# Folding a depthwise convolution into the input projection of a Mamba block inside a fused language-model tower

### What is the reference?

```python
h = h + expert_layer(_layernorm(h))            # one expert per sequence, picked by a gate
x = _layernorm(h)                              # [4, 512, 128]
xz = jnp.einsum('bld,de->ble', x, W_in)        # W_in [128, 512]
xi, z = jnp.split(xz, 2, axis=-1)              # [4, 512, 256] each
# depthwise causal convolution over time, 4 taps per channel
xc = conv_general_dilated(swapaxes(xi, 1, 2), conv_w[:, None, :], window_strides=(1,),
                          padding=[(3, 0)], feature_group_count=256)
xc = jax.nn.silu(xc + conv_b[None, :, None])
dbl = xc @ W_xproj                             # dt, B and C of the scan
dt = softplus(dbl[..., :8] @ W_dt + b_dt)
h_t = h_(t-1) * exp(dt_t * A) + dt_t * x_t * B_t ;  y_t = h_t . C_t     # scan over time
y = (y + xc * D) * silu(z)
out = layernorm(y @ W_out + x) * gamma + beta
```

### What does the change do?

The four taps of the convolution are multiplied into four copies of the `xi` half of `W_in` (`wconv`), made once. GpSimd lays `conv_w` out on diagonals (`taps`, 128 x 1024 f32), two matmuls with a matrix of ones spread them over all partitions, and VectorE multiplies them with `win_sb`. `expand b` then runs, for each of the two `xi` halves, four matmuls into one PSUM bank, the moving operand shifted by 0, 1, 2 and 3 tokens, and as before one matmul for each `z` half: ten f32 matmuls where there were four. ScalarE takes silu with the convolution's bias straight from PSUM. The copy of `xi`, the VectorE convolution, its padding memset and the `smooth` pieces go. `d_diag` is made in the new piece `fold 0`. A spacer tile keeps the tiles behind at their addresses.

```diff
--- before.py
+++ after.py
@@ -101,16 +101,15 @@
 
 
 
-    last = [["gate 0"], [], [], [], ["pick 0"], [], [],
+    last = [["gate 0"], [], [], [], ["pick 0"], ["fold 0"], [],
             ["select 0", "select 1", "update 0", "update 1"],
             ["renorm 0", "expand 0", "renorm 1"], [], [],
-            ["conv 0 0", "gate 1", "expand 1", "conv 0 1", "smooth 0", "pick 1", "conv 1 0", "select 2", "select 3",
-             "update 2", "update 3", "renorm 2", "renorm 3", "expand 2", "conv 1 1", "smooth 1", "expand 3", "conv 2 0",
-             "conv 2 1", "conv 3 0", "conv 3 1"]]
+            ["gate 1", "expand 1", "pick 1", "select 2", "select 3",
+             "update 2", "update 3", "renorm 2", "renorm 3", "expand 2", "expand 3"]]
     for now, more in zip(out[UNITS + LAG - 1:], last):
         for piece in more:
-            kind, k, *half = piece.split()
-            now.append((kind, int(k), int(half[0]) if half else 0))
+            kind, k = piece.split()
+            now.append((kind, int(k), 0))
     return out
 
 
@@ -233,7 +232,10 @@
         sel_mem = sb("sel_mem", [P, 4, B * D], F32, mam)
         w_sel, b_sel = (sel_mem[:, k:k + 2].rearrange("p k (b d) -> p k b d", d=D) for k in (0, 2))
         c_rest = sel_mem[:].rearrange("p k e -> p (k e)").rearrange("p (b n) -> p b n", n=N)
-        xi = sb("xi", [P, NH, B, N + DC - 1], F32, mam)
+        taps = sb("taps", [P, DC, NH, P], F32, mam)
+        wconv = sb("wconv", [P, DC, DI], F32, mam)
+        c_mid = sb("c_mid", [P, B, N], BF16, mam)
+        sb("gap", [P, 1056], F32, mam)
         sz = sb("sz", [P, NH, T], F32, mam)
         xc = sb("xc", [P, NH, T], F32, mam)
         dt = sb("dt", [P, NH, T], F32, mam)
@@ -241,7 +243,6 @@
         dbl_mem = sb("dbl_mem", [P, 2, SPAN], F32, mam)
         dbl = dbl_mem[0:32].rearrange("p k n -> p (k n)")
         c_stack = sb("c_stack", [P, T], BF16, mam)
-        c_mid = sb("c_mid", [P, B, N], BF16, mam)
         a_neg = sb("a_neg", [P, NH, DS], F32, mam)
         d_diag = sb("d_diag", [P, NH, P], F32, mam)
         decay = sb("decay", [P, 4, SPAN], F32, mam)
@@ -249,7 +250,6 @@
         state = sb("state", [P, 2, SPAN], F32, mam)
         read_out = sb("read_out", [P, 4, SPAN], F32, mam)
 
-        conv = [a.rearrange("p k (j n) -> p k j n", n=N) for a in (read_out[:, 0:2], state[:])]
         b_mem = sb("b_mem", [P, 2, SPAN], F32, mam)
 
         b_row = (b_mem[:, 0, :], b_mem[:, 1, :], dbl_mem[:, 0, :], dbl_mem[:, 1, :])
@@ -354,8 +354,8 @@
             sem(n) for n in ("gate_full", "gate_exp", "gate_diag", "gate_rows", "gate_off", "sel_done", "y0_full"))
         bias_in = [sem(f"bias_in{b}") for b in range(B)]
         turned3, xT3_done = sem("turned3"), sem("xT3_done")
-        pads_set, xz_full, xi_done, z_done = sem("pads_set"), sem("xz_full"), sem("xi_done"), sem("z_done")
-        conv_done, xc_done = sem("conv_done"), sem("xc_done")
+        xz_full, z_done, xc_done = sem("xz_full"), sem("z_done"), sem("xc_done")
+        taps_done, taps_spread, wconv_done = sem("taps_done"), sem("taps_spread"), sem("wconv_done")
         beta_added = sem("beta_added")
         c_rest_done, c_mid_done = sem("c_rest_done"), sem("c_mid_done")
         late_mid_done, late_c_done = sem("late_mid_done"), sem("late_c_done")
@@ -548,9 +548,17 @@
                 for kind, k, _ in now:
                     if kind in ("project", "update"):
                         root(k)
-                    if kind == "update" and k == 0:
-
-                        pool.memset(xi[:, :, :, 0:DC - 1], 0.0).then_inc(pads_set, 1)
+                    if kind == "gate" and k == 0:
+
+                        pool.wait_ge(mamba_in, 16 * 12)
+                        pool.wait_ge(parts_done, B)
+                        pool.wait_ge(parts_out[2], 16)
+                        pool.wait_ge(parts_out[3], 16)
+                        nc.gpsimd.tensor_tensor(
+                            taps[:].rearrange("p k h c -> p h k c"),
+                            id_f[:].rearrange("p (x y c) -> p x y c", x=1, y=1).to_broadcast([P, NH, DC, P]),
+                            cw_sb[:].rearrange("p h (k o) -> p h k o", o=1).to_broadcast([P, NH, DC, P]),
+                            ALU.mult).then_inc(taps_done, 1)
                     if kind == "pick":
 
                         pool.wait_ge(gate_off, k + 1)
@@ -692,18 +700,12 @@
             def silus(b):
                 act.wait_ge(xz_full, 2 * b + 1)
                 for half in range(NH):
-                    ins = nc.scalar.copy(xi[:, half, b, DC - 1:], ps[:, 2 + half, :])
-                ins.then_inc(xi_done, 1)
+                    nc.scalar.activation(xc[:, half, b * N:(b + 1) * N], ps[:, 2 + half, :], ACT.Silu,
+                                         bias=cvb_sb[:, half:half + 1]).then_inc(xc_done, 1)
                 act.wait_ge(xz_full, 2 * b + 2)
                 for half in range(NH):
                     ins = nc.scalar.activation(sz[:, half, b * N:(b + 1) * N], ps[:, 2 + NH + half, :], ACT.Silu)
                 ins.then_inc(z_done, 1)
-
-            def conv_silu(b):
-                for half in range(NH):
-                    act.wait_ge(conv_done, NH * b + half + 1)
-                    nc.scalar.activation(xc[:, half, b * N:(b + 1) * N], conv[b % 2][:, half, 1, :], ACT.Silu,
-                                         bias=cvb_sb[:, half:half + 1]).then_inc(xc_done, 1)
 
             for now in SLOTS:
                 for piece in now:
@@ -742,8 +744,6 @@
                         nc.scalar.copy(xT[:, k * N:(k + 1) * N], ps[:, k % 2, :]).then_inc(xT3_done, 1)
                     if kind == "expand":
                         silus(k)
-                    if kind == "smooth":
-                        conv_silu(k)
             def projected(b):
                 act.wait_ge(dbl_full, b + 1)
                 nc.scalar.copy(dbl[:, b * N:(b + 1) * N], ps[0:32, b, :]).then_inc(dbl_done, 1)
@@ -759,9 +759,7 @@
             projected(0)
             projected(1)
             dt_abs_of(0)
-            conv_silu(2)
             dt_abs_of(1)
-            conv_silu(3)
 
             def log_of(q):
 
@@ -1000,20 +998,6 @@
                 link(nc.vector.tensor_tensor(hb, hb, ps[:, b % 2, :].rearrange("p (t d) -> p t d", t=TB), ALU.add))
                 norm_stats(b, h)
 
-
-            def convolve(b, halves):
-                dve.wait_ge(xi_done, b + 1)
-                for half in halves:
-                    if b >= 2:
-                        dve.wait_ge(xc_done, NH * (b - 2) + half + 1)
-                    c0, c1 = conv[b % 2][:, half, 0, :], conv[b % 2][:, half, 1, :]
-                    link(nc.vector.tensor_scalar(c0, xi[:, half, b, 0:N], cw_sb[:, half, 0:1], None, ALU.mult))
-                    link(nc.vector.scalar_tensor_tensor(c1, xi[:, half, b, 1:1 + N], cw_sb[:, half, 1:2], c0,
-                                                        ALU.mult, ALU.add))
-                    link(nc.vector.scalar_tensor_tensor(c0, xi[:, half, b, 2:2 + N], cw_sb[:, half, 2:3], c1,
-                                                        ALU.mult, ALU.add))
-                    nc.vector.scalar_tensor_tensor(c1, xi[:, half, b, 3:3 + N], cw_sb[:, half, 3:4], c0,
-                                                   ALU.mult, ALU.add).then_inc(conv_done, 1)
 
             for now in SLOTS:
                 for piece in now:
@@ -1062,15 +1046,17 @@
                                                 ALU.mult).then_inc(sel_done, 1)
                     if kind == "update":
                         update(k)
-                    if kind == "conv":
-                        if k == j == 0:
-                            dve.wait_ge(mamba_in, 16 * 12)
-                            dve.wait_ge(pads_set, 1)
-                            for half in range(NH):
-                                ins = nc.vector.tensor_scalar(d_diag[:, half, :], id_f[:], ds_sb[:, half:half + 1],
-                                                              None, ALU.mult)
-                            ins.then_inc(diag_done, 1)
-                        convolve(k, (j,))
+                    if kind == "fold":
+                        dve.wait_ge(mamba_in, 16 * 12)
+                        for half in range(NH):
+                            ins = nc.vector.tensor_scalar(d_diag[:, half, :], id_f[:], ds_sb[:, half:half + 1],
+                                                          None, ALU.mult)
+                        ins.then_inc(diag_done, 1)
+                        dve.wait_ge(taps_spread, 1)
+                        nc.vector.tensor_tensor(
+                            wconv[:], ps[:, 4:6, :].rearrange("p a (k c) -> p (a k) c", c=DI),
+                            win_sb[:, 0:DI].rearrange("p (o c) -> p o c", o=1).to_broadcast([P, DC, DI]),
+                            ALU.mult).then_inc(wconv_done, 1)
 
             def c_left_over(b):
                 cols = slice(b * N, (b + 1) * N)
@@ -1425,18 +1411,30 @@
                         for t in range(TB):
```

(24 more changed lines are left out.)

### Where does the old version spend its time?

How to read it: one execution, slowest core, us unless ns; L and a number is a source line. 1 busy time by engine, 2 the same in 40 slices (tenths; PEclk the granted TensorE clock), 3 DMA queues, 4 the chain that set the end, 5 groups by cost and what they waited for, 6 DMA issues and landing times.

```text
span 790.5 us, 6446 instructions
## 1 busy us (share of the span) xinstructions
PE 501.1 (63%) x1818; PEld 243.9 (31%) x1823; DVE 580.9 (73%) x903; ACT 261.8 (33%) x345; POOL 345.5 (44%) x209
## 2 busy tenths in 40 slices
PE   0416539989985669467557673667556757935981
PEld 0202002233333333122222221222222454624971
DVE  1843927878425587999999998999999846784330
ACT  0311225656550528562322203222221253411320
POOL 5720000100004142777777739776774370022773
PEclk9956557999896777678877887778898957975996
DMA  6144511400000001211211131111200490010234
GB/s 181 27 114 110 131 61 51 82 2 2 1 1 14 7 7 61 107 53 56 77 53 53 55 99 60 73 53 60 73 0 0 174 358 8 0 53 23 37 43 66
DMA packets 29889, 49.13 MB, mean 62 GB/s; under 512 B 9368, under 2 KB 21665, under 8 KB 27937
## 3 DMA queue, kind: packets, MB, share of 16 engines
q1 hardware_dynamic: 22774, 40.13, 15.7%
q0 software_dynamic: 4784, 7.22, 5.2%
q10 hardware_dynamic: 2306, 1.48, 0.6%
HBM read 41.03 MB, written 8.67 MB: 63 GB/s over the span
## 4 chain that ended last, share of the span: by engine, by line
POOL 22%; PE 21%; issue 21%; DVE 19%; DMA 9%; ACT 4%; SPq 1%; POOLq 0%; DVEq 0%; PEldq 0%
POOL drive L604 17%; DVE nmax L1026 4%; DMA q_stack<-nmax_row 4%; PE ps L1351 2%; PE ps L1379 2%; PE ps L1369 2%; DMA rows<-route_d,idx_t 2%; PE ps L1436 2%; PE ps L1509 2%; POOL h L513 2%; DMA k_stack<-cb_row 2%; DVE state L1120 1%; POOL rstd L526 1%; DVE hits_x L1184 1%; PE ps L1560 1%
## 5 line engine op out<-in xcount | busy, mean ns | idle before, releaser
L1509 PE MATMUL ps<-read_out,id_f 128*128 128x512 f32 x256 | 162.9, 796 | 111.9 <-DVE read_out L1128 111.9
L1120 DVE TENSOR_TENSOR_SCAN state<-decay,drive 128x1024 f32<-128x1024 f32 x64 | 212.9, 3365 | 2.2 <-POOL drive L604 2.2
L788 ACT ACTIVATE decay<-dt,a_neg 128x1022 f32<-128x1022 f32 x64 | 72.5, 1145 | 185.6 <-DVE state L1120 163.0
L604 POOL TENSOR_TENSOR drive<-dtx,b_mem 128x1024 f32<-128x1024 f32 x32 | 104.0, 3271 | 48.6 <-DVE state L1120 26.7
L1509 PEld LDWEIGHTS ps<-read_out,id_f 128*128 128x128 f32 x256 | 62.5, 256 | 200.3 <-DVE read_out L1128 127.7
L1026 DVE TENSOR_REDUCE nmax<-ps 128x1 f32<-128x512 f32 x128 | 82.9, 687 | 49.4 <-PE ps L1351 48.2
L604 POOL TENSOR_TENSOR drive<-dtx,dbl_mem 128x1024 f32<-128x1024 f32 x32 | 105.2, 3309 | 29.0 <-DVE state L1120 29.0
L725 ACT ACTIVATE probs_mem<-ps 128x1024 f32<-128x1024 f32 x64 | 62.9, 1024 | 56.3 <-PE ps L1369 55.5
L1351 PE MATMUL ps<-k_stack,q_stack 99*128 99x512 bf16 x128 | 56.9, 456 | 27.6 <-DMA k_stack<-cb_row 14.0
L1128 DVE TENSOR_TENSOR read_out<-state,ps 128x1024 f32<-128x1024 f32 x64 | 74.2, 1198 | 0.0
L522 POOL TENSOR_SCALAR vare<-mv 128x4 f32<-128x4 f32 x20 | 4.9, 247 | 103.3 <-DVE mv L884 102.7
(11 more groups left out here) (261 smaller groups left out, 821.4 us busy)
## 6 DMA issues: line engine op xcount, KB each, us to landing
b_mem<-b_d SPq DMA_DIRECT2D x16, 512.0 KB, 3.5
dbl_mem<-b_d SPq DMA_DIRECT2D x16, 512.0 KB, 3.5
w_sb<-w SPq DMA_DIRECT2D x8, 1024.0 KB, 12.3
part_d<-qk_part SPq DMA_DIRECT2D x3, 768.0 KB, 5.8
probs_mem<-key_d SPq DMA_DIRECT2D x4, 512.0 KB, 7.1
q_stack<-part_d SPq DMA_DIRECT2D x3, 384.0 KB
k_stack<-part_d SPq DMA_DIRECT2D x3, 384.0 KB
odd_d<-zero_sb SPq DMA_DIRECT2D x1, 1024.0 KB, 5.2
```

Source lines behind the costliest of these rows:

```text
L604: nc.gpsimd.tensor_tensor(drive[:, n % 4, :], dtx[:, half, q * SPAN:(q + 1) * SPAN], b_row[j], ALU.mult).then_inc(drive_full, 1)
L788: nc.scalar.activation(decay[:, n % 4, :].rearrange("p (b n) -> p b n", n=N)[:, :, 1:], dt[:, half, q * SPAN:(q + 1) * SPAN].rearrange("p ...
L1120: nc.vector.tensor_tensor_scan(state[:, half, :], decay[:, n % 4, :], drive[:, n % 4, :], 0.0, ALU.mult, ALU.add).then_inc(scanned, 1)
L1509: ins = mm(ps[:, 2 * half + b, :], id_f[:], read_out[:, (NH * j + half) % 4, b * N:(b + 1) * N], start=False, stop=True, skip_group_check= ...
```

### What were the times without the change?

| | before |
|---|---|
| time, median of 3 runs | 788.94 us (788.25 to 791.54) |
| span of the profiled execution | 790.5 us |
| PE busy | 501.1 us (63%) |
| DVE busy | 580.9 us (73%) |
| ACT busy | 261.8 us (33%) |
| POOL busy | 345.5 us (44%) |
| chain that ended last | POOL 22%, PE 21%, issue 21%, DVE 19%, DMA 9%, ACT 4% |

### What was predicted before the run?

The order of TensorE's program was taken to bound the changed stage: 21.1 us of added passes less 1.65 us of wait and 1.22 us of silu made 18.2 us slower, 807 us, between 801 and 812.

### Did it help?

The kernel now needs 2.4% more time.

The kernel after takes 809.22 us (median of four runs, 806.71 to 810.95) against 789.17 us for the kernel before, timed on the same chip. The ratio is 1.0243, with a 95% interval of 1.0217 to 1.0269: 20 us slower. The two profiled executions have spans of 790.5 and 809.1 us, a difference of 18.6 us, and that difference is what the traces can account for. In the recorded runs the time is 1.8 us above the span, so the traced execution of the kernel before was about 3.1 us slower than its median and the traced one of the kernel after 1.7 us. Most of the 1.5 us between the two differences lies there.

A forecast was written before the change was run, and what follows sets the result against it.

The forecast's parts named there:

- The direction and the size: Whole kernel: slower by over 0.5% with chance 0.94, by 18.2 us, to 807 us.
- The order of TensorE's program bounds this stage: Where the change acts, the order of TensorE's program sets the time, not VectorE's or TensorE's total.
- VectorE's convolution runs beside it: The convolution, some 22 us of VectorE, runs mostly off the path, so removing most of it gives nothing.
- The price of the added passes: In each expand, six added f32 matmuls, twelve passes at full clock, add 5.3 us; four expands add 21.1 us.
- The wait of `pick_b` behind the convolution: At pick 1, `pick_b` no longer waits behind the convolution on VectorE from 270.42 to 272.07 us: 1.65 us off.
- The last silu of the convolution: The convolution's last silu, on the path in the kernel before, goes: 1.22 us off.
- The collision of GpSimd's multiply with VectorE: Beside the first gate, the fold's GpSimd multiply could hold VectorE: at most about 3 us, taken as nothing.
- The rest of the fold falls into gaps: The fold's work, apart from a possible hold by its GpSimd multiply, falls into gaps and adds nothing.

### Why was the prediction right, and which terms of its sum were off?

The main cause of the measured outcome: the projection of each of the four sequences (expand 0 to 3) got six more f32 matmuls, which are twelve more passes of TensorE, on a path that TensorE carries, and they cost 19.5 us in the trace (3.9 us in expand 0, 5.1 us in expand 1, 10.5 us in expand 2 and 3). With three of the four shifted matmuls left out of the new kernel it took 789.9 us, as the kernel before beside it (789.7 us); with the same number of matmuls put into the kernel before, and VectorE's convolution kept, it took 811.1 us.

- **The direction and the size.** 807 us was predicted, with 801 to 812, and 809.2 us was measured: 20 us slower by the timed runs and 18.6 us by the two traces, for a forecast of 18.2 us. That the forecast came within half a microsecond of the traces is in part luck, since misses of its terms nearly cancelled (below).
- **The order of TensorE's program bounds this stage, and VectorE's convolution runs beside it.** That held; for the order it is shown in part. The kernel before with the convolution left out of VectorE altogether took 789.6 us, ratio 0.9985 (0.9958 to 1.0013). Busy time would have been the wrong measure of what the change frees: 22 us of VectorE's work went, and about 2 us of the path (1.65 us of a wait and 0.5 us behind a silu, below). The Trainium skill, page "TensorE: Matmul & The Clock Gate", section "Step-by-step: what each phase is for", says that matmuls stay in program order. The trace agrees: pick 1's small matmul, which releases the gather for the last two sequences and stands behind expand 1 in TensorE's program, ran at 280.56 us, though VectorE had its input ready at 274.8 us. With it put ahead of expand 1 its result came 5.5 us sooner, counted from the small matmul that starts the choice of the expert, but only 1.6 us of this arrived at the last projections: the next matmuls that this path needs then stood behind expand 1, and expand 1 ran in part at the lower clock and took 11.0 us instead of 8.8 us. How much of expand 1's cost is the order alone was not shown.
- **The price of the added passes, 5.3 us for each expand and 21.1 us in all.** Right for three expands, which grew by 5.1 us (expand 1) and 10.5 us (expand 2 and 3 together). Wrong for expand 0, which grew by 3.9 us. The step that was off took expand 0 as it stood, at the low clock, and put only the added passes at the full clock. The kernel before had the low clock (1.2 GHz) from the start of expand 0 for 5.8 us, the new one for about 3.3 us, and faster passes paid back 1.4 us. This term is not stable from run to run: expand 0 with ten matmuls took 10.5 us in the new kernel, 11.4 us with GpSimd's multiply of the taps moved earlier, and 11.1 us with pick 1 moved.
- **The wait of `pick_b` behind the convolution, 1.65 us taken off.** `pick_b` is VectorE's copy of the result of pick 1's matmul. It held in full: in the new kernel the copy starts 0.03 us behind the end of its matmul, and in the kernel before with the convolution left out the wait was gone too.
- **The last silu of the convolution, 1.22 us taken off.** It went (the shift fell by 1.45 us at the first exp of dt), but 0.99 us of it came back 6 us later. ScalarE reached the copy of the fourth sequence's second projection (of xc) sooner and there had to wait 0.89 us for TensorE, whose eight passes for the third and fourth sequence took 6.37 us, for the most part at the low clock. The net gain was about 0.5 us, and the prediction had missed this second releaser. It is not in every trace: with GpSimd's multiply of the taps moved earlier, these passes took 5.2 us instead of 6.4 us, as the clock was back at the higher level sooner, and nothing came back.
- **The collision of GpSimd's multiply with VectorE, nothing in the middle and at most 3 us above.** It took place and was on the path. While GpSimd multiplied the taps, 1.9 us, a VectorE TENSOR_SCALAR of 2 x 2 elements took 1.53 us instead of 0.22 us, 1.3 us longer, and the shift had grown by 0.8 us at the first transposes of the Mamba block. With the multiply moved 28 us earlier the instruction took 0.22 us again. The kernel then took 808.2 us against 809.2 us, which the intervals do not tell apart. The Trainium skill, page "SBUF — State Buffer", section "SBUF: two separate sides", calls the SBUF ports that VectorE and GpSimd share an exclusive lock: the later of a GpSimd instruction and a VectorE instruction in a two-port mode, or with two SBUF inputs while GpSimd reads SBUF, waits until the other is through. The traces agree as far as they go: the TENSOR_SCALAR on SBUF was held by 1.3 us and an instruction with two SBUF inputs by 4.1 us in the kernel before (4.88 us instead of 0.75 us), while TENSOR_REDUCE with its input in PSUM was not held at all. A CAST of two elements from SBUF (234.38 us, 0.14 us) ran inside the multiply of the taps and was not held either, so not every VectorE instruction on SBUF is.
- **The rest of the fold falls into gaps.** It held. Its matmuls (3.3 us) and its VectorE multiply (1.2 us) are in no line of the chain.

The terms as measured: 0.7 us that the traces already differ by ahead of the change, 0.8 us of the collision, 3.9 + 3.5 us up to `pick_b` (5.1 us of expand 1 less about 1.6 us of the wait), -0.1 us, 10.5 us, -1.5 us, 1.0 us and -0.2 us, which make 18.6 us. The sum had expand 0 at 1.4 us too much; against that stand the silu (0.8 us more taken off than went), the collision (0.8 us, put at nothing) and the 0.7 us ahead of the change, and they nearly cancelled. The timed runs differ by 1.5 us more than the traces do, within the interval of the ratio; the traced execution of the kernel before lay further above its median (3.1 us) than that of the new kernel (1.7 us).

### What carries over to other kernels?

Folding elementwise work into matmuls moves it from one engine to another. Before such a change, ask which of the two carries the chain in that stage, and read this from what releases each step, not from busy shares. Here TensorE carried it: the matmuls of xi grew fourfold in f32, at 3.70 us for eight passes, to take away VectorE instructions that held the path up by 1.65 us. Look also for a small instruction that releases a gather and stands behind a big block of matmuls, and then for the next one that a move would put behind the block: putting the first ahead brought its result 5.5 us sooner and the path 1.6 us.

### What did the runs show of the hardware?

The granted clock rose at different times in the same block of matmuls. In the kernel before TensorE was idle for 5.35 us ahead of the transposes in front of the first projection, and the clock rose from 1.2 to 2.4 GHz about 5.8 us into that projection; in the kernel after it was idle for 4.36 us and the clock rose about 3.3 us in. The same eight passes took 6.56 us in the kernel before, 6.70 us with VectorE's convolution left out, and 5.33 us in the new kernel with three of the four shifted matmuls left out.

After a short pause the clock fell in one kernel and not in another. Twenty passes of the second projection took 8.8 us in the new kernel, at a granted clock of 1.00, where TensorE had been idle for 1.37 us shortly before. In the kernel before with the same number of matmuls put in it had been idle for 2.04 us, the granted clock was 0.50 from 270 to 272 us, and twenty passes took 10.5 us.

An elementwise GpSimd instruction of 1.9 us held a VectorE TENSOR_SCALAR on four elements until it was done itself: 1.53 us instead of 0.22 us. In three traces in which the two fell together it took 1.53 us, and in the four in which they did not 0.22 us.
